# Neighbour differences made three steps ahead of their scores by GpSimd, in six buffers instead of five

### What does this kernel compute?

```python
def _get_graph_features(feats, inds_list, perm, W_lin, b_lin, k=K):
    center = feats[:, :, None, :]
    for inds in inds_list:
        neigh = gather(feats, inds)
        gf = jnp.concatenate([jnp.broadcast_to(center, (B, N, k, C)), neigh - center], axis=-1)
        per_method.append(gf)
    ...
    x16 = x.astype(jnp.float16).astype(jnp.float32)
    scores = jnp.einsum('bihd,bjhd->bhij', qh, qh) / np.float32(np.sqrt(headdim))
    attn = jax.nn.softmax(scores, axis=-1)
    out = jnp.einsum('bhij,bjhd->bihd', attn, qh).reshape(B * N, k, total)
    fused = out @ W_lin.T + b_lin

g1 = _get_graph_features(f0, inds_list, perm1, W_lin1, b_lin1)
h1 = _lrelu(_instance_norm(jnp.einsum('oc,bnkc->bonk', W_conv1, g1), (2, 3)))
feats1 = h1.max(axis=-1)
g2 = _get_graph_features(feats1.transpose(0, 2, 1), inds_list, perm2, W_lin2, b_lin2)
...
```

### Which lines change?

`qc` gets a sixth buffer. `WINDOWS_AT` places the windows that GpSimd makes three steps ahead of their scores instead of two, though not before the step of their features; those of VectorE stay at one step. The windows of piece 2 move ahead of the loop. By the table, GpSimd's windows 3, 5, 6, 7, 10, 11, 14 and 15 each stand one step earlier than before, 9 and 13 stay at steps 7 and 11.

```diff
-QBUF = 5
+QBUF = 6
...
-WINDOWS_AT = [[g for g in range(2, STEPS)
-               if max(LINE.index(g) - (2 if g % PIECES else 1), 0 if g < PIECES else FEATURES_AT[g // PIECES - 1]) == t]
+WINDOWS_AT = [[g for g in range(3, STEPS)
+               if max(LINE.index(g) - (3 if g % PIECES else 1), 0 if g < PIECES else FEATURES_AT[g // PIECES - 1]) == t]
               for t in range(LAST_STEP + 1)]
...
             windows(1)
+            windows(2)
             for t in range(LAST_STEP + 1):
                 if piece_at(t - 1) is not None and t not in TAIL_AT[:B]:
                     spread_max(piece_at(t - 1))
```

### Where does the old version spend its time?

The page is one execution under the profiler, slowest core; times in us unless marked ns, Lnnn a source line. Parts: engine busy times, 40 slices in busy tenths (PEclk is TensorE's granted clock), DMA queues, the critical chain, the costliest instruction groups (busy, mean ns, idle before and its releaser), DMA issues. The chain is left out here.

```text
span 378.8 us, 8314 instructions
## 1 busy us (share of the span) xinstructions
PE 255.9 (68%) x3432; PEld 142.9 (38%) x3436; DVE 255.4 (67%) x683; ACT 92.4 (24%) x195; POOL 86.8 (23%) x69
## 2 busy tenths in 40 slices
PE   0300787066577787865897985977966853999783
PEld 0200226033364443633464654655534313343240
DVE  5988995736946669576586594687788933476233
ACT  1000254024344333144342342332332100010000
POOL 9500760522053320144210170311020001000000
PEclk9999999659868888699697798899899755899967
DMA  7500000184006430017500098701500420000000
GB/s 203 216 1 0 0 1 3 18 88 45 2 4 72 46 36 2 3 13 81 62 2 3 2 351 103 74 11 35 238 0 2 191 82 0 0 2 0 0 0 14
DMA packets 91505, 18.98 MB, mean 50 GB/s; under 512 B 89798, under 2 KB 89990, under 8 KB 90828
## 3 DMA queue, kind: packets, MB, share of 16 engines
q1 hardware_dynamic: 90796, 14.86, 21.6%
q10 hardware_dynamic: 672, 3.60, 2.6%
HBM read 12.69 MB, written 0.13 MB: 34 GB/s over the span
## 5 line engine op out<-in xcount | busy, mean ns | idle before, releaser
L1410 PE MATMUL v_ps<-qc,wv 128*128 128x512 f16 (+2 forms) x216 | 58.5, 404 | 7.7 <-DVE vt L933 6.6
L933 DVE STREAM_TRANSPOSE vt<-v_ps 128x512 f32<-128x512 f32 (+2 forms) x72 | 44.6, 645 | 26.5 <-PE v_ps L1410 26.4
L481 POOL TENSOR_TENSOR md<-mx,cst 128x440 f32<-128x440 f32 (+1 forms) x16 | 19.2, 1198 | 116.3 <-DVE mx L946 114.0
L383 POOL TENSOR_TENSOR qc<-fs,f 128x1320 f16<-128x1320 f32 (+1 forms) x12 | 35.1, 2927 | 26.6 <-ACT fs L554 26.6
L1436 PEld LDWEIGHTS z_ps<-px,vt 128*32 128x32 f32 (+1 forms) x1376 | 32.3, 133 | 23.5 <-issue 21.9
L1436 PE MATMUL z_ps<-px,vt 128*32 128x30 f32 (+1 forms) x1376 | 37.5, 218 | 4.6 <-ACT gc L575 2.0
L1374 PE MATMUL s_ps<-qc,qbd 128*128 128x30 f16 x688 | 20.2, 179 | 29.9 <-DMA qbd<-qc 20.2
L609 ACT ACTIVATE px<-pn,cst 128x440 f32<-128x440 f32 (+1 forms) x48 | 27.9, 648 | 26.0 <-DVE pn L976 26.0
L1374 PEld LDWEIGHTS s_ps<-qc,qbd 128*128 128x128 f16 x688 | 19.3, 99 | 37.9 <-issue 27.6
L944 DVE SCALAR_TENSOR_TENSOR sc<-s_ps,cst,sc 128x440 f32<-128x440 f32 (+1 forms) x32 | 21.2, 663 | 13.9 <-ACT sc L583 12.8
L1410 PEld LDWEIGHTS v_ps<-qc,wv 128*128 128x128 bf16 x216 | 18.6, 104 | 25.4 <-DVE vt L933 8.4
(11 more groups left out here) (274 smaller groups left out, 413.1 us busy)
## 6 DMA issues: line engine op xcount, KB each, us to landing
qbd<-qc SPq DMA_DIRECT2D x48, 88.0 KB
gate_sb<-in_gate SPq DMA_DIRECT2D x1, 2496.0 KB, 8.9
qbd<-in_up SPq DMA_DIRECT2D x1, 2496.0 KB, 8.8
vt<-in_ffn2a SPq DMA_DIRECT2D x1, 2304.0 KB, 8.2
oh<-in_fuse ACTq DMA_DIRECT2D x1, 1792.0 KB, 7.0
qbd<-qc SPq DMA_DIRECT2D x16, 80.0 KB
oh<-in_moe ACTq DMA_DIRECT2D x1, 1024.0 KB, 9.6
upgate_sb<-in_upgate SPq DMA_DIRECT2D x1, 512.0 KB, 3.4
```

The costliest lines, as they stand in the source:

```text
L383: return eng.tensor_tensor(dst, near, mid, ALU.subtract)
L481: pool.tensor_tensor(view(md, 0, P, 0, [[K, n], [1, K]]), view(mx, 0, P, 0, [[1, n], [0, K]]), view(cst, 0, P, CONST_AT["i10"][0], [[0, n] ...
L933: v.transpose(view(vt, 0, P, at, [[oc, n], [1, SLOT]]), v_ps[:, (c % 2) * 512:(c % 2) * 512 + n * SLOT]).then_inc(vt_ready, 1)
L1410: last = mm(v_ps[:, (c % 2) * 512:(c % 2) * 512 + n * SLOT], wv[:, w:w + P], qc[:, o:o + n * SLOT], start=part == 0, stop=part == 2)
```

### How fast was the old version?

| What | us |
|---|---|
| median of 3 runs | 383.53 |
| the profiled execution's own time | 380.58 |
| its span, first to last instruction | 378.8 |
| PE (TensorE matmul) busy | 255.9 |
| DVE (VectorE) busy | 255.4 |
| ACT (ScalarE) busy | 92.4 |
| POOL (GpSimd) busy | 86.8 |

### What did the forecast say?

It took scores as bounded by VectorE's chain or, at each cloud and layer's start, the copy from qc to qbd. Memset and holds added 10.8 us, less about 1.5 us slack: 393 us, 8 times in 10 between 387 and 396.

### What happened to the run time?

New time over old: 1.0233, so slower.

The changed kernel takes 392.5 us (median; 391.18 to 393.01) where the kernel before takes 383.2 us: ratio 1.0233, 95% interval 1.0192 to 1.0273, so 7 to 10 us slower. The same program varies by some microseconds from execution to execution with the granted clock of TensorE; ratios leave disturbed executions out.

The account below looks back on a forecast made before the run.

Parts of the forecast that it names:

- the longer memset: Memset of qc, ahead of VectorE's key chain: the sixth buffer lengthens it by a fifth, 0.6 us.
- remove no wait that ends last: Start of each cloud and layer: the copy waits for VectorE's small corrections, not GpSimd's windows, so earlier windows save nothing.
- Any VectorE operation that meets a running GpSimd operation: Said to be held until that ends: a multiply 3.02 us under a memset, a five-column correction 2.37 us under a window.
- About two corrections: Between two back-to-back GpSimd windows about two of VectorE's five corrections pass; the third is held again.
- the sum: 0.6 us memset plus holds of 2.4, 3, 2.4 and 2.4 us: 10.8 us, before 1.5 us off for slack.
- Added hold: Extra time the corrections are held by added GpSimd work: about 2.4 us at pieces 0, 8 and 12, 3 at 4.
- ahead of the copy that the scores wait for: All 10.8 us was placed before the copy from qc to qbd, for which TensorE waited 20.2 us at four pieces.
- slack: About 1.5 us taken off the 10.8 us total, with no place in the kernel named.
- If the corrections slipped through: Strongest rival: corrections pass between back-to-back GpSimd operations, only the memset left, about 384 us; within 0.5% had chance 0.09.

### Why was the prediction right?

It said 393 us (387 to 396) and the kernel takes 392.5 us, 2.33% more than before (1.92 to 2.73%).

The main cause: GpSimd's windows (the neighbour differences of one of 16 pieces of work, four for each cloud and layer), made one step earlier, follow one another directly behind the features of each cloud and layer, just where VectorE makes five tiny corrections to the first piece's windows, ahead of the copy for the scores and of VectorE's own next work. Each correction reads two tensors of SBUF and is held until the running GpSimd operation ends. The four sets of corrections grew from 4.98, 2.65, 2.66 and 2.64 us to 7.09, 5.78, 5.00 and 4.97 us, 9.9 us in all, and the stretches up to the scores behind them grew by 9.7 us, the longer memset included. With the added windows held back until the corrections were done, and their order kept, the time fell from 392.5 to about 386.1 us, so two thirds of the loss went. With corrections that read one tensor and a scalar and write out a sum, and all else as changed, each set took 0.8 us beside the same windows and the time fell to 381.6 us.

Point by point:

- Making windows earlier was said to remove no wait that ends last. Right: TensorE's wait for the copy only went from 20.2 to 19.3 us.
- Any VectorE operation that meets a running GpSimd operation was said to be held. That is too wide: in the form with one tensor and a sum, a correction of five columns took 0.22 us beside a window. The corrections of this change are of the held kind, so the forecast did not suffer.
- About two corrections were said to pass between two back-to-back windows, the third to be held again. Right, and it carried the sum: at the first piece the first, third and fifth corrections were held, by one window each.
- Added hold: 2.4 us forecast at the first piece and 2.11 measured; 3 and 3.13 at piece 4, 2.4 and 2.34 at piece 8, 2.4 and 2.33 at piece 12. The longer memset, forecast at 0.6 us, delayed VectorE's first multiply by 0.6 us.
- All of it was said to lie ahead of the copy that the scores wait for, with that wait at pieces 0, 4, 9 and 13. The wait is at pieces 0, 4, 9 and 12, and the copy was the way at pieces 0 and 12 alone. At pieces 4 and 8 the delay went through VectorE's queue: TensorE waited 1.69 us for transposes at piece 4, and at piece 8 3.69 instead of 1.35 us for the spread of the maxima (a GpSimd operation on row maxima that VectorE makes). The size held because the corrections stand ahead of both ways.
- 1.5 us were taken off for slack, without a place. Of 3.13 us of hold 2.35 arrived at piece 4, and of 2.33 us 1.25 at piece 12; in return the step to piece 8 grew by 2.9 us for 2.34 us of hold, as TensorE ran at a granted clock of 0.50 right after its longer wait, and piece 0 came 3.1 us later for 2.7 us of hold and memset. That the total still came out within a microsecond is in part luck. At piece 12 TensorE's wait for the copy shrank from 4.01 to 2.98 us, in a step in which the DMA engines were busy 90% of the time before and 87% after; that large loads running at that time pace the copy is inferred, not tried.
- If the corrections slipped through, only the memset was said to be left, about 384 us. The nearest trial, the added windows held back, took about 386.1 us (383.9 to 388.3), which neither confirms 384 nor rules it out. The forecast left a second way out: with corrections that are never held, the spread of the maxima waits behind the early window and the logits (the next VectorE operation) are held in turn. That cost 1.26 us in the step to piece 8. In all the early windows then still cost 1.7% (381.6 against 376.5 us), and with four of them put back the time was 0.9817 of the kernel before, against 0.9807 with all at their old places; but the granted clocks of these kernels differ too (at 0.845 one with the early windows and one with the four put back took 380.95 and 380.88 us), and how much of the rest is the clock is open. In the changed kernel this second way runs beside the held corrections and ends earlier: at pieces 8 and 12 the spread waited 2.12 and 2.11 us for VectorE. So the two costs do not add there, and the sum of the holds alone gave the right time.

The clock alone does not make the loss, though it blurs its size: at a mean granted clock of 0.845 the changed kernel took 392.47 us, the kernel before at 0.844 385.4 to 385.6 us; at 0.849 the changed kernel took 393.01 us, the kernel before at 0.850 382.3 to 383.5 us.

The sixth buffer alone changed nothing that could be measured (0.9978, 0.9926 to 1.0029). Moving only the windows of pieces 10 and 14, with five buffers, cost 0.6% (0.1 to 1.1%).

The Trainium skill, page "SBUF — State Buffer", section "Who interferes with whom", says that a VectorE instruction with two SBUF inputs contends with a GpSimd instruction that reads SBUF, that the contention is an exclusive lock, and that the order of issue decides which of the two blocks. The traces agree: a correction of five columns took 2.37 us beside a window that ran already, and 0.22 us in the form that reads one tensor and writes out a sum.

### What carries over to other kernels?

Before giving an idle engine work earlier, look at what the other engines do at the moment where it will now run: where GpSimd's windows followed one another without a gap, every second one of VectorE's short operations with two SBUF inputs was held by a whole window (about 2.4 us). Writing such an operation with one tensor, a per-partition scalar and a sum that nobody uses freed it; in the kernel before that alone gave 1.9% (1.1 to 2.8%). One tensor and a scalar without the sum was not tried here, and a multiply of that form was held for 3.02 us by a memset. When an undone cost gives back less than its size, look for the wait that ran beside it, and compare the granted clocks.

### What did the runs show of the hardware?

- Where GpSimd operations followed one another without a gap, the held correction and the next one got through at the change from one operation to the other, and the one after was held again, at every such place in the changed kernel: corrections 1, 3 and 5 were held where three operations followed one another (2.4, 2.4 and 2.3 us at piece 0), 1 and 3 where two did.
- The subtract that also writes out an accumulated sum (0.21 to 0.22 us, plus 0.08 us for the sum) was never held by a window, while a subtraction of 440 columns with two SBUF inputs was (1.86 instead of 0.61 us).
- The hold works both ways: VectorE's own large subtraction, which started first, kept its 1.53 us, and the window that started beside it took 3.86 us where one alone took 2.5.
- The step from piece 14 to piece 15, far behind the change and with the same work, took 11.3 us at a granted clock of 1.00 in some kernels and 14.3 to 14.4 us at 0.76 in others, the one with six buffers alone among them (14.32). What decides it was not tried.
